# Order of GpSimd's parts and of the DMA queue in a fused attention layer

## The edit

GpSimd's queue of work in a step takes the split of the maxima (`split_max`, first half of the heads) and the split of the keys (`split(0, ...)`) ahead of `finish` of group 2, which was ahead of both; `finish` of groups 2 and 3 now stand one behind the other at the end of the step. In the SyncE queue the residual loads of groups 2 and 3 and the output store of group 2 move behind the store of the maxima, the store of the keys and the load of the first half of the stack; the store of group 3 moves behind the store of the denominators of group 2.

```diff
@@ SyncE queue, step(s, par)
                     store_parts(1, q_stored, n(2, 5))
-                if active(s, -1):
-                    load_x3(s - 1, 2, n(16, 0), n(128, -64))
-                    load_x3(s - 1, 3, n(16, 0), n(128, -64))
                 if active(s, 0):
                     store_den(par, 1, n(4, 2))
-                if active(s, -1):
-                    store_out(s - 1, 2, n(4, -1))
                 if active(s, 1):
                     store_max_rows(1 - par, 0, n(2, 3), n(32, 32), n(32, 48))
                 if active(s, 2):
...
                     load_stack(s + 2, par, 0, n(L, 2 * L))
                 if active(s, -1):
-                    store_out(s - 1, 3, n(4, 0))
+                    load_x3(s - 1, 2, n(16, 0), n(128, -64))
+                    load_x3(s - 1, 3, n(16, 0), n(128, -64))
                 if active(s, 0):
                     store_den(par, 2, n(4, 3))
+                if active(s, -1):
+                    store_out(s - 1, 2, n(4, -1))
+                    store_out(s - 1, 3, n(4, 0))
                 if active(s, 2):
                     wait(sp, st_ready, n(32, 32))
                     load_stack(s + 2, par, 1, n(L, 2 * L))
@@ GpSimd, step(s, par)
                     split(1, 2 * (s + 2))
-                if active(s, -1):
-                    finish(s - 1, 1 - par, 2)
                 if active(s, 1):
                     split_max(2 * (s + 1), "mta", s + 2)
                 if active(s, 2):
                     split(0, 2 * (s + 2) + 1)
                 if active(s, -1):
+                    finish(s - 1, 1 - par, 2)
                     finish(s - 1, 1 - par, 3)
```

## The computation

```python
x = x + L0(x); x = x + L1(x); x = x + L2(x)      # attention, convolution, GRU
def L3(x, mask, Wq, Wk, Wv, b):                  # B=16, C=256, T=512, H=16, Dh=16
    proj = lambda W: einsum('oc,bct->bto', W, x).reshape(B, T, H, Dh).transpose(0, 2, 1, 3)
    Q, K, V = proj(Wq), proj(Wk), proj(Wv)
    att = einsum('bhqd,bhkd->bhqk', Q, K) / sqrt(Dh) + b[0]
    m = mask[:, None, None, :]
    att = softmax(att * m + (1 - m) * -1e30, axis=-1)
    y = einsum('bhqk,bhkd->bhqd', att, V)
    return y.transpose(0, 2, 1, 3).reshape(B, T, C).transpose(0, 2, 1)
x = x + L3(x, cond_2048, Wq, Wk, Wv, b)
```

## Where the time went without the edit

| what | value |
|---|---|
| time, median of 3 runs | 3199.84 us (3193.64 to 3199.87) |
| time of the profiled execution | 3205.41 us |
| span of the profile | 3203.6 us |
| TensorE busy (matmuls) | 2771.4 us (87%) |
| VectorE busy | 1949.0 us (61%) |
| ScalarE busy | 1245.4 us (39%) |
| GpSimd busy | 639.2 us (20%) |
| mean granted TensorE clock | 0.943 |

### One profiled run, no edit

The page is one execution under the profiler, slowest core; times in us unless marked ns, Lnnn a source line. Parts: engine busy times, 40 slices in busy tenths (PEclk is TensorE's granted clock), DMA queues, the critical chain, the costliest instruction groups (busy, mean ns, idle before and its releaser), DMA issues. The chain is left out here.

```text
span 3203.6 us, 117209 instructions
## 1 busy us (share of the span) xinstructions
PE 2771.4 (87%) x48924; PEld 1531.6 (48%) x48924; DVE 1949.0 (61%) x3754; ACT 1245.4 (39%) x1939; POOL 639.2 (20%) x736
## 2 busy tenths in 40 slices
PE   6999999998599999999999999848887788878873
PEld 2333333332588888888888888712222222222220
DVE  4555555557577767676767674467666566656660
ACT  1444445444011111111111111116666676656664
POOL 0000000000011212121212111242334333433332
PEclk8999999999799999999999999969998899889897
DMA  1211011101000000000000000023333433343332
GB/s 53 88 49 47 24 47 47 44 27 31 24 0 0 0 1 0 0 0 1 0 1 0 0 0 0 1 71 87 103 110 101 106 99 108 94 116 90 111 80 66
DMA packets 129544, 146.40 MB, mean 46 GB/s; under 512 B 23574, under 2 KB 89062, under 8 KB 129426
## 3 DMA queue, kind: packets, MB, share of 16 engines
q1 hardware_dynamic: 116754, 138.77, 15.9%
q10 hardware_dynamic: 12672, 6.29, 0.7%
HBM read 100.60 MB, written 44.40 MB: 45 GB/s over the span
## 5 line engine op out<-in xcount | busy, mean ns | idle before, releaser
L1368 DVE TENSOR_REDUCE x<-exp_ps 128x2 f32<-128x1024 f32 x352 | 427.1, 1222 | 260.1 <-PE exp_ps L1471 259.9
L834 PE MATMUL exp_ps<-region,gru_hT 128*16 128x128 f32 x16384 | 495.5, 273 | 0.4 <-DVE gru_hT L931 0.4
L834 PEld LDWEIGHTS exp_ps<-region,gru_hT 128*16 128x16 f32 x16384 | 431.5, 103 | 19.6 <-DVE gru_hT L931 1.1
L1314 ACT ACTIVATE region<-exp_ps,x 128x1024 f32<-128x1024 f32 x336 | 370.4, 1109 | 95.3 <-PE exp_ps L1446 95.3
L536 DVE TENSOR_REDUCE l_maxes<-exp_ps 128x2 f32<-128x1024 f32 x176 | 215.2, 1224 | 223.4 <-PE exp_ps L602 221.0
L869 ACT ACTIVATE gru_r<-exp_ps 128x128 f32<-128x128 f32 x256 | 71.1, 278 | 713.3 <-PE exp_ps L834 713.3
L767 POOL TENSOR_TENSOR xT<-xT,gru_hT 128x64 f32 (+1 forms) x256 | 135.9, 531 | 1000.4 <-DVE gru_hT L931 632.7
L896 DVE SCALAR_TENSOR_TENSOR xT<-x,condT,xT (+1 forms) x420 | 318.8, 803 | 1.1 <-issue 1.1
L820 PE MATMUL exp_ps<-region,gru_x_st 128*32 128x128 f32 x8192 | 294.2, 274 | 0.0
L1459 PE MATMUL bank<-region,x 128*17 128x512 f32 x2048 | 284.5, 629 | 8.7 <-ACT region L1314 5.3
L1471 PE MATMUL exp_ps<-region 52*128 52x512 f16 x704 | 144.2, 407 | 161.1 <-DMA region<-mask_bias_rows 129.5
(11 more groups left out here) (168 smaller groups left out, 3995.6 us busy)
## 6 DMA issues: line engine op xcount, KB each, us to landing
region<-key_query_scratch SPq DMA_DIRECT2D x128, 192.0 KB
l_rden<-rden_scratch SPq DMA_DIRECT2D x64, 256.0 KB
key_query_scratch<-x SPq DMA_DIRECT2D x48, 256.0 KB, 3.0
key_query_scratch<-region SPq DMA_DIRECT2D x48, 256.0 KB, 2.5
l_out<-x_scratch SPq DMA_DIRECT2D x64, 192.0 KB
l_xin<-in_x SPq DMA_DIRECT2D x16, 512.0 KB, 4.3
l_rden<-rden_scratch SPq DMA_DIRECT2D x128, 64.0 KB, 2.0
l_xres<-in_x SPq DMA_DIRECT2D x16, 512.0 KB, 3.6
```

The costliest lines, as they stand in the source:

```text
L834: last = pe.matmul(out[QW * j:QW * j + rows, cols], hT[:, p, k, 0:rows], wh[:, k, j, gate, :], start=False, stop=True, skip_group_check=True)
L1314: act.activation(probs[:, 2 * (seg % 2) + hp, :, :], pairs[ring.place[2 * slot]][:, :, :], ACT.Exp, scale=factors[:, 2:3])\
L1368: dve.tensor_reduce(maxes[:, half, qt, head % HH:head % HH + 2], pairs[ring.place[2 * slot + 1]][:, :, :], AX_X, ALU.max).then_inc(taken[" ...
```

## Expected

A loop through GpSimd, the queue and TensorE was taken to set the last layer's step, about 64.6 us. Some 9 us less 0.5 over 13 steps made 110 us: about 3090, predicted as 3092 us, range 3060 to 3140.

## Measured

The edit saved 2.3% of the run time.

The changed kernel takes 3126.2 us (median of 4 runs, 3125.49 to 3128.72) against 3199.86 us before (median of 4): a ratio of 0.9774, 95% interval 0.9757 to 0.9791, or 73.7 us less. The profiled execution has a span of 3123.8 us against 3203.6 us.

What follows compares the result with a forecast made beforehand.

Steps and rivals of the forecast that it cites:

- a loop through GpSimd, the queue and TensorE: Last layer: no engine is full; this loop sets the step, about 64.6 us.
- the splits would follow each other at once: GpSimd: maxima's split right behind the queries' split (done 2651.06); keys' split waits for ScalarE's part, done 2656.79.
- TensorE's wait for the stack would nearly go: TensorE, slot 0: waits up to 15.1 us; stack would land near 2670, about when TensorE wants it.
- only 9 of 12 us: Step loop: stack lands 12 us earlier, but later residual loads and the copy leave some 9 us a step.
- the hold on GpSimd's copy: GpSimd to TensorE: copy ends near 2678.5 after group 3's addition near 2677; slot 2 transposes wait for it.
- 8.5 us a step predicted: Last layer's step: gain of some 9 us less about 0.5 for later issues.
- 0.5 us for the queue's tail: Queue: second half of the stack and the denominators issued later, costing about 0.5 us a step.
- The maxima's store was taken to land as before: Queue: keys' store out near 2659.3 instead of 2671.41, stack landing near 2670, 12 us earlier.
- not 8.8: Residual loads, beginning near 2665: 8.8 us from first issue to addition, so group 2 is added near 2674.
- the prediction's times give 55.4: GpSimd's copy for the next transposes: forecast to end near 2678.5.
- the prediction had 110: Last layer, total gain: 13 steps x 8.5 = 110 us, giving about 3090 us.
- The rival named there: Residuals land over 10 us later, loop grows 2 us a step: about 3226 us; slower by over 0.2%: chance 0.05.

## Afterwards

### Why the prediction was right in the direction and high in the size

**Main cause.** The gain of 73.7 us comes from taking the finishing of the third group of heads, which sat idle some 8 us a step for its residual (8.64 us in one), out from between the queries' split and the splits of maxima and keys, on GpSimd and in the queue. GpSimd's order alone, with the queue as before, took 3156.26 us, 42.7 us less; with the output stores moved as well it was 3138.03 us; with the residual loads moved as well, the full change, 3126.2 us. TensorE's wait for the first half of the stack fell from 129.5 to 28.2 us.

**Right: what bounds the kernel and what leaves the loop.** The prediction said that a loop through GpSimd, the queue and TensorE sets the step of 64.6 us, that the splits would follow each other at once, and that TensorE's wait for the stack would nearly go. The profile after shows the splits without idle time between them and that wait at 28.2 us, 15.0 of them in one early step; that the loop set the step shows in the step's fall from 64.7 to 59.3 us with the same instructions.

**Right: that the late residuals close the new loop.** The prediction kept only 9 of 12 us because the residual loads now come behind the stack's. With these loads cut to a tenth of their rows in the same place, they were added 4.6 us after their first issue instead of 6.9, a step took 2.6 us less, and the kernel took 3089.07 us: their landing lies in the loop.

**Wrong: by which way they close it.** The prediction put the hold on GpSimd's copy, for which the transposes at slot 2 wait. They do wait, 3.4 us a step on the mean, but with the copy put ahead of the finishing the kernel took 3129.3 us, no less; the wait moved to the reciprocals. In the changed kernel's chain the loop runs through the queue: eight output stores (4.4 us from the first issue to the end of the last), the stack's second half (2.5 us), denominators, reciprocals. With the stack's second half put ahead of the output stores it took 3138.43 us, as the residuals then landed 2.3 us later and the copy became the link. Both ways start from the same landing and are about equally long: from the last addition to the store of the reciprocals 14.4 us by the queue, 13.2 us by the copy.

**Wrong: the size, 8.5 us a step predicted and 5.4 us measured.** Two terms of its sum were too small, counted in one step each from the transposes at slot 2 (2583.57 us after, 2623.14 us before).

- The prediction allowed 0.5 us for the queue's tail. The reciprocals' store went out 12.0 us after the transposes (2595.57), against 9.2 us before (2632.31): 2.8 us later, so this term is 2.3 us short. Before, the queue had issued the second half of the stack while TensorE stood waiting for the first; now these issues and the output stores stand between the residuals and the denominators.
- The maxima's store was taken to land as before, in 1.6 us. It took 3.6 us: it is issued 4.5 us behind the first part of the queries' store (2619.20 and 2614.71), three transfers of 256 KB, where before it had followed some 17 us behind. That is 1.9 us. That the queries' store is what holds it back is read from these neighbours; no run moved that store.

One term was off the other way: from first issue to the addition the residuals took 6.9 us, not 8.8, which gives 1.9 us back; that this made up for the maxima's store was luck. Of the 3.1 us that a step fell short, 2.3 are thus the queue's tail, and the remaining 0.8 lie in the issues between the keys' store and the first residual load (6.5 us instead of 5.7). The copy ended 58.9 us after the transposes, where the prediction's times give 55.4 and its 0.5 for the tail. And 13 steps at 5.4 us give 71 us of the measured 73.7, where the prediction had 110. The rival named there, residuals so late that the loop grows, did not come about.

The Trainium skill, in "DMA: Bandwidth & Descriptors", section "Queues, rings and completion order", says that each DMA engine takes the descriptors of a ring in order and that the semaphore's increment lands only after that engine's earlier writes. The traces agree: the same 24 KB store needs 1.6 us with the queries' store (768 KB) about 10 us or more back, 3.6 us just behind it, and 7.6 us where the residual loads had been put back between the two. With GpSimd's order changed alone, four output stores (128 KB) were issued until 0.1 us ahead of it, and it stayed at 1.6 us.

### What to carry to other kernels

Where one queue serves several stages in program order, a small transfer on the critical path can pay for the bytes still under way ahead of it (here 768 KB and more did, 128 KB did not); price it from a row with the same neighbours, not from where it stood before. When a part is moved out of a loop, follow the loop once more around, including what now stands ahead of the next step's first transfers: the part that moved back here closed the loop again by two ways of nearly equal length, and taking the visible one out brought nothing. A wait that is seen on the busiest engine need not be the link; moving its cause away and timing it tells.

### What the runs showed of the hardware that was not expected

The landing time of one and the same store of 24 KB, from its issue to the issue that waits for it, was 1.6 us with the queries' store (768 KB) about 10 us or more back, even where four output stores (128 KB) had been issued until 0.1 us before it. It was 3.6 us when issued 4.5 us behind the queries' store, and 7.6 us where the residual loads (448 KB) had been put back between the two; the mean of 13 steps is 7.4 us. With these loads cut to 48 KB, in the same number of issues, it was 4.2 us on the mean. It works the other way too: the stack's second half, 800 KB issued directly behind the residual loads, lengthened the landing of those from 6.83 to 9.11 us after their last issue, so a transfer issued later also slowed the earlier ones.

TensorE's mean granted clock over eleven steps rose as its waits went: 0.89 before, 0.95 after the change, 0.99 with the residual loads back in their early place and cut to 12 of 112 rows. In the last ten of these latter steps, where TensorE waited for the stack by 0.5 us at most, it was 1.00, its upper level (2.4 GHz). The same 3344 matmuls took 572.5, 567.6 and 546.4 us.
